# A graph layer on one core: 24 instead of 16 batches multiplied by the weight in stage 1, six odd batches summed by GpSimd, another order of copies and of quad 0

**Trace summary.** The page is one execution under the profiler, slowest core; times in us unless marked ns, Lnnn a source line. Parts: engine busy times, 40 slices in busy tenths (PEclk is TensorE's granted clock), DMA queues, the critical chain, the costliest instruction groups (busy, mean ns, idle before and its releaser), DMA issues.

```text
span 948.2 us, 12421 instructions
## 1 busy us (share of the span) xinstructions
PE 909.9 (96%) x4603; PEld 770.4 (81%) x4607; DVE 725.0 (76%) x1492; ACT 352.1 (37%) x565; POOL 215.2 (23%) x178
## 2 busy tenths in 40 slices
PE   3899999798999999999999999999999999999997
PEld 2655565787888888888888988888889888888886
DVE  7899568999978879786858676758586766767687
ACT  4799818542212121223233423342424342424130
POOL 3588533102211111130201111111111111111111
PEclk9899999999999999999999999999999999999999
DMA  9999981321706244361524333241524242424022
GB/s 361 350 347 376 389 316 59 156 89 45 260 25 249 86 181 141 125 199 67 176 91 149 118 115 153 94 173 67 192 76 178 89 178 89 178 76 169 34 101 89
DMA packets 37485, 151.88 MB, mean 160 GB/s; under 512 B 3376, under 2 KB 3504, under 8 KB 34224
## 3 DMA queue, kind: packets, MB, share of 16 engines
q1 hardware_dynamic: 37424, 151.07, 43.3%
HBM read 108.07 MB, written 42.99 MB: 159 GB/s over the span
## 4 chain that ended last, share of the span: by engine, by line
PE 82%; DVE 9%; ACT 6%; issue 2%; DMA 0%; DVEq 0%; ACTq 0%
PE ps L1311 67%; PE ps L1246 7%; ACT main L495 4%; DVE bmem L915 3%; DVE stats L712 2%; PE ps L1089 2%; PE ps L1167 2%; PE ps L1148 1%; ACT bmem L502 1%; DVE bmem L908 1%; PE ps L1108 1%; PE ps L1224 1%; DVE main L1026 0%; DVE bmem L927 0%; ACT half_std L484 0%
## 5 line engine op out<-in xcount | busy, mean ns | idle before, releaser
L1311 PE MATMUL ps<-bmem,main 128*128 128x256 f32 x3136 | 690.4, 379 | 7.4 <-DVE main L993 3.8
L1311 PEld LDWEIGHTS ps<-bmem,main 128*128 128x128 f32 x3136 | 589.7, 190 | 85.2 <-issue 5.5
L463 POOL TENSOR_TENSOR main<-main 128x256 f32<-128x256 f32 x32 | 27.5, 859 | 533.0 <-ACT main L621 477.2
L993 DVE TENSOR_TENSOR main<-ps,main 128x512 f32<-128x512 f32 x124 | 76.5, 623 | 82.4 <-PE ps L1311 82.4
L593 ACT ACTIVATE main<-ps 128x512 f32<-128x512 f32 x88 | 52.3, 597 | 199.9 <-PE ps L1246 199.9
L1002 DVE TENSOR_TENSOR main<-main 128x256 f32<-128x256 f32 (+1 forms) x256 | 119.4, 539 | 0.0
L453 POOL TENSOR_TENSOR main<-main 128x256 f32<-128x256 f32 (+1 forms) x96 | 92.1, 985 | 118.9 <-DVE main L986 118.9
L1246 PEld LDWEIGHTS ps<-w_sb,main 128*128 128x128 f32 x704 | 91.2, 191 | 4.8 <-ACT main L537 0.6
L1246 PE MATMUL ps<-w_sb,main 128*128 128x128 f32 x704 | 91.8, 275 | 0.5 <-issue 0.5
L833 DVE TENSOR_TENSOR main<-main 128x256 f32<-128x256 f32 x112 | 47.0, 420 | 53.8 <-PE ps L1311 50.6
L712 DVE BATCH_NORM_STATS2 stats<-main 128x6 f32<-128x512 f32 x128 | 81.0, 672 | 4.6 <-DMA main<-in_x 4.6
(11 more groups left out here) (98 smaller groups left out, 534.9 us busy)
## 6 DMA issues: line engine op xcount, KB each, us to landing
main<-in_x SPq DMA_DIRECT2D x108, 512.0 KB, 5.6
main<-in_x SPq DMA_DIRECT2D x32, 1024.0 KB, 7.0
out<-main SPq DMA_DIRECT2D x31, 1024.0 KB, 4.9
main<-spill SPq DMA_DIRECT2D x9, 1024.0 KB, 6.9
bmem<-in_L_gnn_gumbel SPq DMA_DIRECT2D x8, 1024.0 KB, 8.9
spill<-bmem SPq DMA_DIRECT2D x8, 1024.0 KB, 13.5
spill<-main SPq DMA_DIRECT2D x2, 512.0 KB, 2.9
out<-main SPq DMA_DIRECT2D x1, 512.0 KB, 4.9
```

The costliest lines, as they stand in the source:

```text
L993: dve.tensor_tensor(at, piece(slot, b), at, ALU.add).then_inc(s, 1)
L1311: last = pe.matmul(piece(slot, b)[:, QUARTER * e:QUARTER * (e + 1)], left_[:, blk(c)], right_[:, c, :], start=slot in FRESH and b < 3 and ...
```

**Starting point.**

- median of 3 runs: 948.14 us (946.9 to 948.69)
- profiled execution, its own time: 950.07 us
- its span, first to last instruction: 948.2 us
- mean granted TensorE clock: 0.993
- TensorE / VectorE / ScalarE / GpSimd busy: 96% / 76% / 37% / 23%

**Computes.**

```
h = relu(layernorm(x, axis=-1))
x_avg = mean of h over the 64 batches           # per node
x_norm = x_avg / |x_avg|
sim = (x_norm @ x_norm.T + 1) * 0.5              # 1024 x 1024
adj = (sim + gumbel0 > 1 - sim + gumbel1)
nmask = clip(adj + adj.T + eye); common = nmask @ nmask.T
W = adj * where(valid, common^2 / max(common), 0)
Wn = dinv[:, None] * W * dinv[None, :]           # dinv = column sums ** -0.5
out = x + (Wn^T applied to (h @ weight) of every batch) + bias
```

**Change tried.**

`SPILLED` has 12 pairs instead of 8, so 24 batches are multiplied by the weight in stage 1, copied into `kept` and spilled, and quads 2 to 7 are loaded (`LOADED`); quads 1 and 8 to 15 are weighed. `kept` would no longer fit beside the gumbel buffers `gin`, so the first four pairs live in slots 16 to 23 (`HOMES`), under `gin`, and are spilled before the gumbel loads, which wait for them. The thresholds wait for the spills of slots 0 to 7, which are now groups 4 to 7. GpSimd adds both batches of the pairs in `BOTH` (4, 8, 12, 16, 20, 24) and the even one of pair 31; TensorE leaves these out. ScalarE copies a pair's two products after the relus two and three pairs later; VectorE copies the last pair's. For the groups 0 to 2 `std` stands after both pairs. The first four scalings read PSUM; ScalarE copies the second half of the columns first, and the first half after the weigh chunks of `AFTER`. In quad 0 `finish(quad, 1)` and two of four banks of `add_kept(quad, 6)` come before `finish_kept`, and GpSimd starts finishing after the last sums of quad 0 instead of after the last `inner_of`.

```diff
-    SPILLED = [1, 3, *range(5, PAIRS - 3, 4)]
-    AHEAD = [0, 2]
+    SPILLED = [0, 1, 3, 5, 7, 9, 12, 14, 17, 19, 22, 25]
+    AHEAD = [2, 4]
+    HOMES = [*range(16, 24), *range(16)]
...
+    BOTH = range(4, PAIRS - 4, 4)
...
-    BEFORE, AFTER = (-1, 0), (-1, 1)
-    FIRST_CHUNKS = (BEFORE,) * 2 + (AFTER,) * 4 + ((1, 3),) * 6
+    BEFORE, AFTER, LATER = (-1, 0), (-1, 1), (-1, 2)
+    FIRST_CHUNKS = (BEFORE,) * 2 + (AFTER,) * 2 + (LATER,) * 2 + ((1, 3),) * 6
...
+        def spill_below(i):
+
+            return max(g for g in range(KEPT // 2) if HOMES[2 * g] <= i <= HOMES[2 * g] + 1)
...
+            for k in range(C, C + KC):
+                spill_group(spill_below(2 * k))
+            for i in range(GSLOTS):
+                sp.wait_ge(s_spill[spill_below(2 * C + 2 * min(i + 1, KC - 1))], 16)
                 load_gumbel(i)
-                load_gumbel(i + 1)
-                spill_group(i)
-                spill_group(i + 1)
+                if i % 2:
+                    spill_group(spill_below(2 * i - 2))
+                    spill_group(spill_below(2 * i))
...
-            for p in range(PAIRS - 1):
-                pool.wait_ge(s_h, 2 * p + 1)
-                wait(pool, s_even, p)
-                pool.tensor_tensor(hsum[:, :], hsum[:, :], h1[:, p % HPAIRS, 0, :], ALU.add).then_inc(s_even, 1)
+            for p in range(PAIRS):
+                for b in range(2 if p in BOTH else 1):
+                    pool.wait_ge(s_h, 2 * p + b + 1)
+                    wait(pool, s_even, evens(p - 1) + b)
+                    pool.tensor_tensor(hsum[:, :], hsum[:, :], h1[:, p % HPAIRS, b, :], ALU.add).then_inc(s_even, 1)
...
-            pool.wait_ge(s_inner, 7)
+            pool.wait_ge(s_comb, 28)
...
-                    if p == pairs[0] and t != 1 and t + 1 < len(GROUPS):
+                    if p == pairs[-1 if t < 3 else 0] and t + 1 < len(GROUPS):
                         std(t + 1)
-                        if p - 2 in SPILLED[2:]:
-                            keep(p - 2, 0)
-                        if p - 4 in SPILLED[2:]:
-                            keep(p - 4, 1)
-                    elif t == 1 and p == pairs[1]:
-                        std(2)
-                    if p - 3 in SPILLED[:2]:
-                        keep(p - 3, 0)
+                    if p - 3 in SPILLED[:-1]:
                         keep(p - 3, 1)
+                    if p - 2 in SPILLED[:-1]:
+                        keep(p - 2, 0)
...
             weigh(0, BEFORE)
-            for f in range(2):
-                act.wait_ge(s_rep, 3 + f)
-                act.activation(columns[:, half(f)], ps[:, 1 + f, :], ACT.Copy).then_inc(s_repc, 1)
+            act.wait_ge(s_rep, 4)
+            act.activation(columns[:, half(1)], ps[:, 2, :], ACT.Copy).then_inc(s_repc, 1)
             weigh(0, AFTER)
+            act.wait_ge(s_scaled, KC)
+            act.activation(columns[:, half(0)], ps[:, 1, :], ACT.Copy).then_inc(s_repc, 1)
+            weigh(0, LATER)
...
                     aggregate(t)
+                    for b in range(2):
+                        n = KEPT - 2 + b
+                        dve.wait_ge(s_hw, n + 1)
+                        dve.tensor_copy(kept[:, HOMES[n], :], bank(2 + 2 * b, 2)).then_inc(s_kept_last, 1)
                     whole_chain(t)
...
             def threshold(i):
-                dve.wait_ge(s_spill[i // 2], 16)
+                dve.wait_ge(s_spill[spill_below(i)], 16)
...
-            dve.wait_ge(s_repc, 1)
+            dve.wait_ge(s_rep, 3)
             for i in range(KC):
-                scaled(i, 0)
+                scaled(i, 0, ps[:, 1, :])
...
             inner_of(0)
+            dve.wait_ge(s_repc, 2)
             for i in range(KC, C):
-                scaled(i, 0)
+                scaled(i, 0, columns[:, half(0)])
...
+                if quad == 0:
+                    finish(quad, 1)
+                    add_kept(quad, 6, u_keep, s_ukeep, s_g21, range(2))
                 finish_kept(quad, 1, v_keep, s_g22, 16 * quad + (0 if quad + 1 < QUADS else 8))
-                finish(quad, 1)
+                if quad:
+                    finish(quad, 1)
...
-                for b in ((0, 1) if p == PAIRS - 1 else (1,)):
+                if p not in BOTH:
                     for f in range(2):
...
-            pe.wait_ge(s_kept, KEPT)
+            pe.wait_ge(s_kept_last, 1)
             late_times_weight(0, 2)
```

74 lines of the change are left out of this document (39 added, 35 removed).

**Estimate beforehand.** TensorE, busy 96% of the span, was taken to bound the kernel in the quads: -14.2 (quads) + 2.0 (stage 1's queue) - 1.5 (quad 0) = -13.7 on 948.2, to 934.5; median 934.4, range 931.5 to 940.

**Outcome.** New time over old: 0.9868, so faster.

The changed kernel takes **935.35 us** (median of 4 runs, 934.96 to 936.61) beside 948.28 us for the kernel before (4 runs, 946.9 to 948.69): a ratio of 0.9868, 95% interval 0.9851 to 0.9886. The profiled execution has a span of 933.7 us where it was 948.2. The prediction was 934.4, range 931.5 to 940.

The account below looks back on a forecast made before the run.

Parts of the forecast that it names:

- The sum, -13.7: Whole kernel: quads, stage 1's DMA queue and quad 0 together take 13.7 us off the span of 948.2.
- The quads, -14.2: Quads 6 and 7, loaded and no longer weighed: 16 half batches of 0.89 us leave TensorE, 14.2 us less.
- Stage 1, ScalarE: Stage 1: six more copies cost 5.5 us, recovered idle time returns 4.9; ScalarE ends at 112.4, GpSimd at about 114.9.
- Stage 1, the queue, +2.0: End of stage 1 and stage 2: later DMA landings delay sums, guard and transposes; 2.0 us more, bounds 0 and 4.5.
- The last one is what the transposes wait for: Stage 2: the transposes wait for the comparison behind gumbel 7's load, 0.5 to 3.7 us late, less 0.3.
- the sixteenth MB: DMA queue behind the last load of x: gumbel 7 lands at 137.4 to 140.6, the comparison 0.5 to 3.7 us late.
- Quad 0, -1.5: Ahead of and in quad 0: new order and GpSimd's later start outweigh a 0.95 us VectorE delay; 1.5 us less.
- GpSimd beside VectorE: Quad 0's sums: VectorE took 0.95 us beside GpSimd against 0.42; by the exclusion rule alone moving GpSimd gains nothing, 935.8.
- The queue hides everything: Rival, stage 1's queue: at 2.5 us a MB and the last x load as early as before, nothing waits; 932.4, chance 0.2.
- The queue costs in full: Rival, stage 1's queue: 2.8 us a MB and a start 3 us late cost 4.5 or more; 937 to 939, chance 0.17.
- GpSimd becomes the bound: Rival, stage 1: seven more additions exceed GpSimd's spare time, sums start 4 us late; 937.5 to 940, chance 0.13.
- Slower by dry waits: Rival: SyncE's queue runs dry at four spill waits, 3.8 us each, 15.2 together; 949.6 or 953, chance 0.03.

Follow-up runs that it names:

- 16 kept: Changed kernel with only the 8 pairs of before multiplied and spilled in stage 1, all other edits kept: 946.8 us, ratio 0.9981.
- the six kernels that share the stage: The changed kernel and five variants edited only after the stage, the same program up to its end; transposes at 141.25 to 142.74 us.
- the copy ahead of the relu: Changed kernel with ScalarE's copy of the first half of the columns ahead of the relu that waits for a load: 935.35 us, one run.
- the kernel with the filled rest: Changed kernel with 24 small products nobody reads in TensorE's rest before quad 0's first product: 935.52 us, one run.
- five odd batches: Changed kernel with threshold(0) behind the sums, column copy before the waiting relu, two spills among x loads, and GpSimd summing pairs 4 to 20's odd batches: 931.19 us.

**Why the prediction was right, and where it was not.**

**The sum, -13.7: near, in part by luck.** It was laid on a span of 948.2 and handed to the median of 948.14, though these belong to different executions: the profiled one had taken 950.07. The traces differ by 14.5 us, the medians by 12.9, and the sum lies between. The terms for the stages ahead of the loop, +2.0 and -1.5, make +0.5; by the traces it is -0.2, by the medians +1.4.

**The quads, -14.2: right.** Measured -14.29, with the 16 half batches at 0.89 each; undone alone (16 kept), the loop is back at 696.183.

**Stage 1, ScalarE: right.** 7 us idle left were predicted, 6.8 are there; the relus end at 111.81, 112.4 was predicted. GpSimd was put at 114.9 and ended at 116.05. The trace has 89.8 us of additions, 11.9 of early waits (12 were counted), and 4.1 in 29 pauses of 0.14 between additions that follow at once. The 92.7 was made from 4.88 for two, which holds a pause for every second addition only, so it was 1.2 short of the 93.9. In the changed kernel that is covered by threshold(0), which ends at 117.14; in every kernel in which the threshold is out of the way it is the next bound.

**Stage 1, the queue, +2.0: the sign and the dates right, the step that sets it wrong.** Its three dates all fell within their brackets: sums 117.06 (116.2 to 117.6), guard 121.52 (121.1 to 122.9), the end of GpSimd's last threshold 139.65 (139.3 to 142.5). The transposes came +0.98, and +0.98 to +2.46 over the six kernels that share the stage, so the 2.0 lies among them; that is luck, since the step behind it failed. It is "The last one is what the transposes wait for": they wait for the guard. From it 19.43 us are needed at full clock in five kernels, with GpSimd's last threshold ending anywhere from 134.95 to 140.01; the sixteenth MB, for which the term took the middle of 0 to 4.5, would have counted from 139.75 on, and in no run cost more than 0.13. What was due in the profiled execution is the guard's 0.69 and 0.29 of TensorE's clock. The latter was not in the prediction at all; in other runs it was 0 to 2.5, so it is the widest unknown of this stage.

**Quad 0, -1.5: measured -1.05 (the 0.20 at the second slot and the stage's 0.85), and its pieces.** VectorE's wait behind the relu was put at 0.95 and is 0.88 (undone alone, 0.93), and it hangs on TensorE's clock 17 us earlier: with full clock there it is 0.22 us or nothing. The order and GpSimd's start were to bring 0.5 + 1.38 + 0.95 - 0.35 = 2.5 with the wait taken out, and from the second scalings to the second slot they bring 1.93 (58.50 us for 60.43). Undone alone VectorE's order costs 1.54 of that stretch and GpSimd's start 0.94; the two overlap. The step left out is that TensorE's dates up to 241.80 don't count in quad 0: VectorE has no pause longer than 0.13 us from 186.73 on, so TensorE's lost 1.7 us at half clock cost nothing, and neither did a first product 2.7 us later at full clock; only late and at half clock together (the copy ahead of the relu) it cost 0.44.

**GpSimd beside VectorE.** GpSimd's additions and VectorE's sums of two SBUF tiles do hinder each other: 0.95, 0.94 and 0.83 against 0.42, and 1.49 when GpSimd starts in the middle. The Trainium skill, SBUF — State Buffer, section on who interferes with whom, excludes the two for the whole instruction, and by it alone moving GpSimd's work gains nothing, 935.8. The trace agrees with the exclusion, not with the zero: the late start saves 1.48 us at the sums of slot 6 and gives 0.54 back at those of quad 1. The 1.32 more at `finish_kept` against the earlier trace rows is not given back by it: `finish_kept` takes 4.88 with GpSimd early too, and 4.10 with VectorE's order of before, so 0.78 of it comes with the new order, in which GpSimd's additions of 235.96 to 238.78 run into it. The seven more additions of stage 1 left VectorE's statistics alone: 0.673 us each for 0.672.

**Rivals.** "The queue hides everything" asked for 2.5 us a MB and no delay of the last load; the guard's gumbel came 0.91 late, so no. "The queue costs in full" asked for 4.5 us or more at the transposes, and six kernels have 1.0 to 2.5. "GpSimd becomes the bound" (its terms add up to 937.4 to 939.4, not to 940) was nearer than its 0.13: its additions end 1.0 us ahead of where they would count, and with the threshold moved they count. "Slower by dry waits" was priced 3.8 a wait and costs 2.1 at the guard, 2.5 at the end of the kernel.

**What to carry to other kernels.**

A chunk of work that leaves the engine that bounds a loop comes back whole (14.29 for 14.24 predicted); the errors are all in the stages ahead of the loop, where three or four waits end within one us of each other. There, ask of each wait what comes at the same moment anyway: a releaser named by the trace may be a tie (GpSimd's last threshold), and a long idle or a half clock on an engine costs nothing while another one works through without a gap. When an engine is given work to relieve another, look for the piece after which it ends last: five odd batches beat six by 1.7 us. And before two traces are compared, look where each lies among the runs of its kernel: here one was 1.8 us above its median.

**What was not expected of the hardware.**

- TensorE's granted clock fell to 0.50 behind a rest of 2.38 us in one kernel and stayed at 1.00 behind one of 3.75 us in another; the length of the rest alone doesn't tell. With 5.5 us of products that nobody reads in the rest it was 1.00, in one run.
- In 120 to 124 us the changed kernel had a granted clock of 0.57, and the kernel with the filled rest, the same program up to there, 0.50 for longer; from guard to transposes 19.73 and 21.92 us. A single run of two kernels that differ by a us says little unless this window is read beside it.
- VectorE's threshold, a subtraction of two 128x1024 float32 operands in SBUF, took 1.22 us alone and 1.60, 2.13, 2.36 and 2.53 beside a GpSimd addition.
- With 1 MB transfers of both directions queued, the DMA engines gave 423 to 431 GB/s in 109.6 to 120 and 416 in 95 to 115; with each landing awaited before the next issue 248 in 95 to 115.
